# Normalising each node block inside the edge stages of a graph network, four groups apart, instead of after them

**Trace summary.** How to read it: one execution, slowest core, us unless ns; L and a number is a source line. 1 busy time by engine, 2 the same in 40 slices (tenths; PEclk the granted TensorE clock), 3 DMA queues, 4 the chain that set the end, 5 groups by cost and what they waited for, 6 DMA issues and landing times. The chain is left out here.

```text
span 8109.0 us, 159823 instructions
## 1 busy us (share of the span) xinstructions
PE 4793.3 (59%) x25109; PEld 3804.3 (47%) x25110; DVE 4695.0 (58%) x11682; ACT 1645.3 (20%) x7006; POOL 5017.7 (62%) x5296
## 2 busy tenths in 40 slices
PE   3444444444455666666666756666666666789994
PEld 3433333333343444444444544444444444559993
DVE  7722222222237777777777777777777777754445
ACT  3400000000022111111111321111111113563331
POOL 0177777777755777777777247777777774025552
PEclk9999999999997787777777787777777776869997
DMA  5411111111125555555555245555555553412226
GB/s 204 162 29 29 29 29 29 29 29 29 29 48 138 139 139 139 139 139 138 137 137 142 72 124 139 139 139 139 137 137 137 137 140 83 138 52 70 70 70 218
DMA packets 535757, 851.98 MB, mean 105 GB/s; under 512 B 150727, under 2 KB 382400, under 8 KB 528286
## 3 DMA queue, kind: packets, MB, share of 16 engines
q0 software_dynamic: 227424, 539.88, 26.5%
q1 hardware_dynamic: 265512, 274.99, 11.6%
q10 hardware_dynamic: 42006, 30.02, 1.2%
HBM read 750.79 MB, written 82.11 MB: 103 GB/s over the span
## 5 line engine op out<-in xcount | busy, mean ns | idle before, releaser
L767 POOL DMA_INDIRECT gat_rows<-gat_table,gat_idx x3254 | 3083.9, 948 | 1064.9 <-issue 960.2
L892 PE MATMUL gat_ps_sum<-gat_msg,gat_hot 128*128 128x260 f32 x6656 | 2318.8, 509 | 1143.5 <-DVE feat L911 1140.7
L892 PEld LDWEIGHTS gat_ps_sum<-gat_msg,gat_hot 128*128 128x128 f32 x6656 | 1590.9, 250 | 1498.7 <-DVE gat_msg L947 1147.0
L767 POOL DMA_INDIRECT gcn_rows<-gcn_table,gcn_idx x1614 | 1524.5, 945 | 787.3 <-issue 482.1
L892 PE MATMUL gcn_ps_sum<-gcn_rows,gcn_hot 128*128 128x64 f32 x3328 | 814.0, 426 | 1230.0 <-DMA gcn_rows<-gcn_table,gcn_idx 721.3
L892 PEld LDWEIGHTS gcn_ps_sum<-gcn_rows,gcn_hot 128*128 128x128 f32 x3328 | 740.7, 327 | 1303.3 <-DMA gcn_rows<-gcn_table,gcn_idx 655.0
L911 DVE SCALAR_TENSOR_TENSOR feat<-gcn_ps_sum,in_first,feat 128x64 f32 x416 | 117.9, 283 | 1573.9 <-PE gcn_ps_sum L892 1573.9
L875 PEld LDWEIGHTS gat_ps_near<-gat_tab,gat_hot_t 128*128 128x128 bf16 x6656 | 271.5, 102 | 827.0 <-issue 597.4
L875 PE MATMUL gat_ps_near<-gat_tab,gat_hot_t 128*128 128x24 bf16 x6656 | 311.4, 178 | 485.1 <-DVE gat_hot L923 481.8
L923 DVE TENSOR_TENSOR gat_hot<-gat_count,mod_t 128x512 f32<-128x512 f32 x832 | 566.4, 681 | 1.4 <-issue 0.3
L922 DVE TENSOR_SCALAR gat_hot_t<-gat_mod,part 128x512 bf16<-128x512 bf16 x832 | 309.7, 372 | 426.4 <-DMA gat_mod<-mod_rows 395.3
(11 more groups left out here) (308 smaller groups left out, 6355.8 us busy)
## 6 DMA issues: line engine op xcount, KB each, us to landing
gat_mod<-mod_rows SPq DMA_DIRECT2D x832, 128.0 KB
gat_ahead<-gat_table SPq DMA_DIRECT2D x6400, 1.0 KB
gi_mods<-mod_rows SPq DMA_DIRECT2D x52, 1024.0 KB, 4.6
gat_rows<-gat_table,gat_idx POOLq DMA_INDIRECT x3254
gcn_ahead<-gcn_table SPq DMA_DIRECT2D x3200, 0.2 KB
gcn_ahead<-gcn_table ACTq DMA_DIRECT2D x3200, 0.2 KB
gat_ahead<-gat_table ACTq DMA_DIRECT2D x3072, 1.0 KB
gcn_rows<-gcn_table,gcn_idx POOLq DMA_INDIRECT x1614, 2.4
```

The source lines that it names most:

```text
L767: pool.indirect_dma_start(B["rows"][:, j, k, :], None, table, bass.IndirectOffsetOnAxis(ap=B["idx"][:, j, k:k + 1], axis=0)).then_inc(rows ...
L892: mm = pe.matmul(B["ps_sum"][b][:, 0:width], B["hot"][:, j, k, :], rhs, start=(k == 0), stop=(k == CH - 1))
```

**Timings so far.**

| | before |
|---|---|
| median of 3 executions | 8114.35 us (8105.13 to 8119.65) |
| the profiled execution: span | 8109.0 us |
| GpSimd busy | 5017.7 us (62%) |
| TensorE busy | 4793.3 us (59%) |
| VectorE busy | 4695.0 us (58%) |
| ScalarE busy | 1645.3 us (20%) |

**Task.**

```python
def _batch_norm(x, g, b):
    m = x.mean(0)
    v = x.var(0)
    return g * (x - m) * jax.lax.rsqrt(v + BN_EPS) + b
...
def _gcn_conv(x, src, dst, W, b, n):
    ...
    out = jax.ops.segment_sum(h[src] * norm[:, None], dst, n)
    return out + b
def _gat_conv(x, src, dst, W, a_src, a_dst, b, n):
    ...
    wsum = jax.ops.segment_sum(w, dst, n)
    att = w / wsum[dst]
    out = jax.ops.segment_sum(att[:, :, None] * h[src], dst, n)
    return out.reshape(n, H * HID) + b
...
h = jax.nn.relu(_gcn_conv(x, src, dst, W_gcn, b_gcn, n))
h = _batch_norm(h, g0, beta0)
h = _gat_conv(h, src, dst, W1, a_src1, a_dst1, b1, n)
h = jax.nn.elu(_batch_norm(h, g1, beta1))
h = _gat_conv(h, src, dst, W2, a_src2, a_dst2, b2, n)
h = jax.nn.elu(_batch_norm(h, g2, beta2))
```

**Modification.** Division, transposing and statistics of block w move into the edge stage that sums it. In every fourth turn of the loop over groups one block is handled: VectorE divides it into a small tile of two slots (even) 36 groups behind the sums, TensorE transposes it, ScalarE copies it back to feat, and VectorE takes its statistics some turns later. The statistics are kept for each of the 98 blocks instead of for each pair or four of them. The fast way through an edge stage is now taken only if, besides the old condition, no group lags its block by more than 35 groups. The weights of both GAT layers are loaded and prepared ahead of the GCN edge stage, where VectorE and TensorE do this before their loops. The stages after the edges keep only what comes after the statistics; the general way through an edge stage gets the same steps as a loop behind it.

```diff
@@ -38,7 +38,8 @@
 GE = CH * P
 RING = 4
 HELPERS = {False: ((16, 2), (16, 9)), True: ((16, 2), (32, 9))}
-PREP = 8
+BEAT = 4
+LAG = 36
 FILLERS = 4
...
-                dve.tensor_reduce(wide[:, :], most[:, :], AX, ALU.max).then_inc(spread_in, 1)
+                link(dve.tensor_tensor(apart[:, 0, :], most[:, :], least[:, :], ALU.subtract))
...
+                behind = apart[:, 1, :]
+                link(dve.tensor_scalar(behind, lw[:, :], -float(BEAT), K["part"][0:GT, 0:1], ALU.mult, ALU.add))
+                link(dve.scalar_tensor_tensor(out=behind, in0=K["count"][0:GT, 0:NT], scalar=float(GT), in1=behind,
+                                              op0=ALU.mult, op1=ALU.add))
+                link(dve.tensor_scalar(behind, behind, float(P - LAG), None, ALU.add))
+                dve.tensor_reduce(wide[:, :], apart[:, :, :].rearrange("g a t -> g (a t)"), AX, ALU.max
+                                  ).then_inc(spread_in, 1)
...
+        steps.append((N["beats"](N["copy"], act, turn), -LAG - 3))
...
-        pace(pe, NG, [(total, 1), (look, 3)] if gat else [(total, 0)], TURN)
+        steps = [(total, 1), (look, 3)] if gat else [(total, 0)]
+        pace(pe, NG, steps + [(N["beats"](N["turn"], pe, TURN), -LAG - 2)], TURN)
...
-        steps = [(messages, 1), (add, -1), (logits, 2), (hots, 3)] if gat else [(add, 0), (hots, 3)]
+        def after_adds(fn):
+
+            def run(dve, w, b):
+                adds = BEAT * w + LAG
+                dve.wait_ge(added, min(adds, NG) if isinstance(adds, int) else adds)
+                fn(dve, w, b)
+            return run
+
+        own = [(N["beats"](after_adds(N["invert"]), dve, TURN), -LAG)] if gat else []
+        own.append((N["beats"](N["shape"] if gat else after_adds(N["shape"]), dve, TURN), -LAG - 1))
+        last = [(N["beats"](N["spread"], dve, TURN), -LAG - 6)]
+        if gat:
+            steps = [(messages, 1), (add, -1)] + own + [(logits, 2), (hots, 3)] + last
+        else:
+            steps = [(add, 0)] + own + [(hots, 3)] + last
         pace(dve, NG, steps, TURN)
 
     return dict(gather=gather, send=send, act=act_program, pe=pe_program, dve=dve_program)
...
+        turn_ps = T.ps("ps_turn")
...
+        N = window_norm(T, K, S, L, layer, FEAT if gat else HID, gat, turn_ps)
+        ready = prepare(T) if prepare else None
+        fast = fast_edges(L, M, K, S, B, N, src, table, mod_rows, width, gat)
...
-                either(act, fast["act"], slow["act"] if gat else None)
+                def general(act):
+                    if gat:
+                        slow["act"](act)
+                    N["alone"](act, [(N["copy"], 0)])
+                if layer == 0:
+                    act.wait_ge(K["cols_in"], K["cols_all"])
+                either(act, fast["act"], general)
+                N["finish_act"](act)
...
+                N["clear"](dve)
+                if ready:
+                    ready["dve"](dve, B["ps_sum"])
+                either(dve, fast["dve"], general)
+                N["finish_dve"](dve)
 
...
+                if ready:
+                    ready["sp"](sp)
...
+    def clear(dve):
+        if KF < P:
+            dve.memset(even[:, :, :], 0.0).then_inc(rec_made, 1)
+            dve.wait_ge(rec_made, 1)
+
...
+    def invert(dve, w, b):
+        wait(dve, shaped, w - 1)
+        dve.reciprocal(rec[:, b, :], feat[:, one(w), FEAT:ROW].squeeze(1)).then_inc(rec_made, 1)
+
+    def shape(dve, w, b):
+        v = feat[:, one(w), 0:F].squeeze(1)
+        wait(dve, turned, w - 1)
+        if gat:
+            dve.wait_ge(rec_made, w + 1)
+            by = rec[:, b, :].unsqueeze(2).to_broadcast([P, HEADS, HID])
+            dve.tensor_tensor(even[:, b, :].rearrange("p (h f) -> p h f", h=HEADS),
+                              v.rearrange("p (h f) -> p h f", h=HEADS), by, ALU.mult).then_inc(shaped, 1)
+        else:
+            dve.tensor_scalar(even[:, b, 0:F], v, K["dinv"][:, one(w)], None, ALU.mult).then_inc(shaped, 1)
+
+    def turn(pe, w, b):
+        pe.wait_ge(shaped, w + 1)
+        wait(pe, copied, w)
+        for k in range(KP):
+            mm = pe.transpose(ps[:, k * P:(k + 1) * P], even[:, b, k * P:(k + 1) * P], K["ident"][:, :])
+        mm.then_inc(turned, 1)
+
+    def copy(act, w, b):
+        act.wait_ge(turned, w + 1)
+        v = feat[0:KF, one(w), 0:KP * P].squeeze(1)
+        if gat:
+            act.copy(v, ps[0:KF, 0:KP * P]).then_inc(copied, 1)
+        else:
+            act.activation(v, ps[0:KF, 0:KP * P], ACT.Relu, bias=bias).then_inc(copied, 1)
+
+    def spread(dve, w, b):
+        n = TAIL if isinstance(w, int) and w == NW - 1 else P
+        dve.wait_ge(copied, w + 1)
+        for k in range(KP):
+            ins = dve.bn_stats(st[0:KF, k:k + 1, one(w), :].squeeze(1).squeeze(1),
+                               feat[0:KF, one(w), k * P:k * P + n].squeeze(1))
+        ins.then_inc(counted, 1)
...
+    def finish_dve(dve):
...
+        dve.wait_ge(counted, NW)
         for k in range(KP):
             ins = dve.bn_aggr(both[0:KF, k, :], st[0:KF, k, :, :].rearrange("p t s -> p (t s)"))
...
+    def beats(fn, eng, ring):
+
+        def step(i, c):
+            if c % BEAT:
+                return
+            w = ring // BEAT * i + c // BEAT
+            if not isinstance(w, int) or w < NW:
+                fn(eng, w, c // BEAT % 2)
+        return step
+
...
+    def sp_program(sp):
+        sp.wait_ge(cleared, 1)
+        with M.nc.allow_non_contiguous_dma(reason="a head's 64 values down the partitions"):
+            for n, W, a_src, a_dst, F, KP, KF, wt, heads in jobs:
+                sp.dma_start(K["w_in"][n][0:KF, :, 0:FEAT], W.rearrange("(k p) f -> p k f", p=KF)
+                             ).then_inc(loaded, 16)
+                for h in range(HEADS):
+                    rows = slice(HID * (h % 2), HID * (h % 2) + HID)
+                    for q, a in enumerate((a_src, a_dst)):
+                        col = q * HEADS + h
+                        sp.dma_start(heads[rows, h // 2, col:col + 1],
+                                     a[h:h + 1, :].rearrange("a f -> f a")).then_inc(loaded, 16)
+
...
+        pe.wait_ge(loaded, 16 * (1 + 2 * HEADS) * len(jobs))
...
-        norm = norm_programs(T, M, K, S, L, layer, F, elu)
...
-                sp.dma_start(w[0:KF, :, 0:FEAT], W.rearrange("(k p) f -> p k f", p=KF)).then_inc(w_in, 16)
-                sp.wait_ge(cleared, 1)
-                with nc.allow_non_contiguous_dma(reason="a head's 64 values down the partitions"):
-                    for h in range(HEADS):
-                        rows = slice(HID * (h % 2), HID * (h % 2) + HID)
-                        for q, a in enumerate((a_src, a_dst)):
-                            col = q * HEADS + h
-                            sp.dma_start(heads[rows, h // 2, col:col + 1],
-                                         a[h:h + 1, :].rearrange("a f -> f a")).then_inc(w_in, 16)
...
-                norm["dve"](dve, weights)
...
-                norm["pe"](pe, weights)
-                pe.wait_ge(wa_got, KP)
...
-        build_edges(nc, "gcn_", T, K, S, src, table0, mod_rows, HID, False, K["spread_ok"])
+        K["w_in"] = [T.sb(f"w_in{n}", [P, -(-g[0].shape[0] // P), WIDE]) for n, g in enumerate(gats)]
+        build_edges(nc, "gcn_", T, K, S, src, table0, mod_rows, HID, False, K["spread_ok"], 0,
+                    lambda U: prepare_weights(U, T, K, S, [g[0:3] for g in gats]))
...
-                norm["dve"](dve)
```

More of the change, by code:

```diff
@@ L246, in build_edge_tables @@
         lm = T.sb("lm", [GT, NT])
+        apart = T.sb("apart", [GT, 2, NT])
         wide = T.sb("wide", [GT, 1])
@@ L309, in _ @@
                 dve.tensor_copy(least_i[:, :], least[:, :])
-                link(dve.tensor_tensor(most[:, :], most[:, :], least[:, :], ALU.subtract))
-                dve.tensor_reduce(wide[:, :], most[:, :], AX, ALU.max).then_inc(spread_in, 1)
+                link(dve.tensor_tensor(apart[:, 0, :], most[:, :], least[:, :], ALU.subtract))
                 dve.tensor_scalar(lw_i[:, :], least_i[:, :], 7, None, ALU.logical_shift_right)
@@ L725, in weights, with fast_edges @@
     return B["weight"][b][:, 0:CH * HEADS].rearrange("p (c h) -> p c h", c=CH)
-def fast_edges(L, M, K, S, B, src, table, mod_rows, width, gat):
+def fast_edges(L, M, K, S, B, N, src, table, mod_rows, width, gat):
     NG = S.NG
@@ L1092, in any_edges, with build_edges @@
     return dict(gather=gather, act=act_program, pe=pe_program, dve=dve_program)
-def build_edges(nc, L, M, K, S, src, table, mod_rows, width, gat, flag):
+def build_edges(nc, L, M, K, S, src, table, mod_rows, width, gat, flag, layer, prepare=None):
     with ExitStack() as scope:
@@ L1100, in build_edges @@
         G = general_buffers(T, gat)
+        turn_ps = T.ps("ps_turn")
         if gat:
             B["weight"] = [G["ps_rel"], G["ps_as"]]
-            own = T.ps("ps_own")[:, 0:S.NW * HEADS].rearrange("p (w h) -> p w h", h=HEADS)
```

(169 more changed lines are left out.)

**After the run.** Change in run time: -1.6%.

The change took the kernel from 8116.45 us to 7985.27 us (medians of 4 executions each, 7984.48 to 7985.47 after): a ratio of 0.9839, 95% interval 0.9827 to 0.9851, or 121 to 140 us. The span of the profiled execution went from 8109.0 to 7983.4 us, 125.6 us less. The forecast was 7996 us.

What follows compares the result with a forecast made beforehand. The prediction took GpSimd's gather issue to bound the edge stages. Of 171 us idle, 158 us go and 40 us come back, a gain of 118 us: 7996 us, range 7965 to 8045.

Steps and rivals of the forecast that it cites:

- That the moved work fits into VectorE's waits: Edge stages: about 1.2 us of VectorE work every four groups fits its waits for gathered rows, 1.24 us in the row shown.
- The rival of the prediction: Edge stages: inserted work delays freeing buffers; GpSimd pays 1.5 us a block in GAT, 0.6 in GCN; near 8345 us; slower 0.05.
- What was to be saved: GpSimd's idle stretches of 29, 73 and 69 us after the edge stages: 171 us, of which 158 us go.
- The weights ahead of the GCN loop: Before the first GCN sum: 34 DMA issues, 20 us, with transposes nearly 30 us; GpSimd's four groups cover about 20; 12 lost.
- the 40 us that were to come back: All costs set against the 158 us saved: 24 us last blocks and aggregation, 12 us weights, 4 us feed-forward loads.
- Last blocks behind the last sum: End of each edge stage: the last three or four blocks are handled after the last sum, 6 us a stage.
- Longer aggregation: After each edge stage: aggregating statistics over 98 entries takes 2 us longer a stage.
- Loads and clearing ahead of the feed-forward stage: Ahead of the feed-forward stage: loads that hid behind the norm come out, 4 us (estimate).

**Why the prediction was right, and which terms it mis-sized.**

**The main cause.** GpSimd sets the pace of the edge stages: it issues a gather every 1.25 us, and in the first GAT stage before the change 1627 gathers of 0.948 us with 0.305 us between them fill 2038 of 2056 us. Work that runs between two edge stages, while it has nothing to issue, lengthens the kernel by its whole length. Division, transposing and statistics were three such stretches. With the change, the time from the last gather of an edge stage to the first work of the next layer fell from 36.6 to 16.8 us, from 86.3 to 26.3 us and from 82.7 to 29.1 us, 133.3 us together; the span fell by 125.6 us, the median by 131 us. Run behind the sums instead of inside the loops, the very same steps made the kernel 8323.6 us, 347 us slower than the changed one, so it is the overlap that pays and not the form of the steps. A small part comes from the weights, which are now prepared early: in the first two of the old stretches VectorE spent 1.9 and 4.5 us on them, work and waits together; the third had none to prepare and fell by 53.5 us all the same.

**That the moved work fits into VectorE's waits** was forecast from its wait for gathered rows, 1.24 us in the turn that was shown. The size held, the wait named was only one of two. In an equal window of 1450 us of a GAT stage GpSimd issued 1152 gathers before and 1153 after, while VectorE went from 73% to 77% busy, 59.9 us more. Its wait for rows grew from 131.7 to 161.8 us; its wait for the destinations' places, which SyncE loads, fell from 181.1 to 90.3 us. Together they fell by 60.7 us, so the work went into both waits as one store of idle time. Without any of the block work the three gather stretches were 3.3 us of 6143 us shorter. Four more passes of statistics per block left the ratio to the kernel before at 0.9839. Sixteen more broke it: 8399.7 us, with VectorE busy 93%. So the margin is finite: about 0.78 us a group in GAT with the change in place, worked out from the run with sixteen. The rival of the prediction, GpSimd held up by 1.5 us for each block and a kernel of about 8345 us, did not come.

It is not quite free for GpSimd: the 74 gathers that started while a division of the moved work was running took 1051 ns in the mean, up to 1227 ns, and the others 950 ns, 7.5 us in all. Gathers that started during the moved statistics took 947 ns, and with sixteen more passes of statistics and VectorE 93% busy a GAT gather took 948 ns in the mean. The Trainium skill ("SBUF — State Buffer", section "Terms") says that VectorE and GpSimd share a pair of ports and that the loser waits for the other's whole instruction. The delay, at most 279 ns of a division of 410 ns, agrees with such a wait; the trace shows the delay and not the ports, and beside the statistics it shows none.

**What was to be saved** was sized at 158 us of the three stretches (171 us less 13 us that stay). The old stages' end, from aggregation to first use, was 2.8, 4.6 and 4.6 us, so that term was right.

**The weights ahead of the GCN loop** were the step that missed: 12 us were taken for them, and they cost about 1.6 us, GpSimd's one pause of 1.88 us instead of 0.30 us. The count of loads was wrong: two matrices and 2 x 8 columns are 18 issues, 11.3 us on the queue, not 34 issues and 20 us. The first sum came 12.6 us later than before, and the four groups that GpSimd can gather ahead (356.1 to 376.2 us) covered almost all of it. The 10 us between 12 and 1.6 us are the largest single difference between the forecast gain of 118 us and the 125.6 and 131 us measured.

**The small terms** came near. Last blocks behind the last sum: forecast 18 us, measured 3.5 + 4.8 + 4.9 = 13.2 us, and a run without block work came out 11.8 us faster. Longer aggregation: forecast 6 us; in GAT it takes 5.48 us instead of 2.88 us, and over the three stages 7.2 us more. Loads and clearing ahead of the feed-forward stage that had been hidden: forecast 4 us; from aggregation to first exponential it is 5.8 us instead of 1.7 us, 4.2 us more. Not foreseen: in front of the first exponential of the second GAT layer's input stands a table load of 1.28 us that used to run beside the working out of scale and shift.

**Left out of the sum** was any growth of the gather stretches, which are 8.4 us longer in the profiled execution. 1.6 us is the pause above. In the two GAT stages they grew by 4.5 us: the gathers that started in a division cost 7.5 us, the other gathers took 2 ns more each, and the longer pauses shrank by 12.0 us. With the block work left out the three stretches are 5.1 us longer than before the change, with it behind the sums 0.4 us, with four more passes 2.4 us, so about 5 us is scatter between executions, kernels and the two chips, and how much of the 8.4 us is more than that stays open.

So part of the closeness of the forecast gain, 118 us, is luck: of the 40 us that were to come back 26.2 came (1.6 + 13.2 + 7.2 + 4.2), and the 6.8 us of longer stretches and the table load of 1.28 us, which no term held, made up for 8.1 of the 13.8 us that did not.

**What to carry to other kernels.**

When one engine sets the pace and the others wait on it, look for the stretches in which that engine is idle, and move their work into the loop where the others wait, even in a form that costs more by itself: here the moved steps need 1.1 to 1.3 us a block when run alone and nearly nothing when spread over four groups. Measure the margin rather than the busy share: the waits of the engine that gets the work are the room, all of them summed over an equal stretch (1.06 us a group before and 0.85 us after here; a single turn misleads), and adding more of the inserted work shows how much is left. Then look whether the pacing engine's own instructions became longer beside the moved ones, as some gathers did beside the division here (1051 ns for 950 ns). What then remains at the end of a stage is the lag of the last blocks, the aggregation, and the start-up work that the old stage had hidden, so list that before counting the gain.

**What the runs showed of the hardware.**

32 statistics of 128 elements, one after another on VectorE, took 6.27 us, 196 ns each from start to start, while one record lasts 274 ns in the mean: the next instruction begins before the record of the last one ends. Adding up mean durations overcounts such a run by 40%, and that is what made the expectation of the run with sixteen passes too high. The Trainium skill ("VectorE: DVE Perf Modes", section "Two Vector instructions with no wait between them") says that only certain instructions, which it calls held, start when every earlier one has finished; the overlap of these statistics agrees with that.

An idle time named "issue" can hide a wait. With sixteen more passes of statistics a block GpSimd stood still for 3.50 us until VectorE's messages came, and the trace put this down to issue. Of the 170 pauses over 0.35 us in its two GAT stages 158 ended 0.80 to 0.83 us after a messages instruction had ended. Over both stages "issue" rose from 949.5 to 1347.4 us and the wait for messages only from 30.7 to 77.8 us. A pause that is longer than the usual 0.30 us between two gathers is best compared with what VectorE finished just before.

GpSimd's gathers are sensitive to what VectorE runs when they start. In the GAT stages of the changed kernel a gather that started in a division (128x256 f32) took 1051 ns in the mean, one that started in the comparison of 128x512 bf16 numbers that the kernel also had before 978 ns, and one that started in any other instruction of VectorE or beside none 947 to 949 ns. The earlier in the division it started, the longer it took: 1177 ns within the first 100 ns of the division, 1092 ns in the next 100 ns and 981 ns in the third.
